# A two-layer decoder on one core: strip rows, first weights, cross attention's mask and the order of the engines changed

## The chip, the cores and the metric

The kernel runs on one core of a Trainium2 chip. The metric is the device time in microseconds of one execution. The engines are PE (TensorE, matrix products), DVE (VectorE), ACT (ScalarE), POOL (GpSimd) and SP (SyncE), which here only issues transfers. Each works through its own list of instructions in a fixed order; semaphores tie them together.

## The reference, cut to what matters

`x` is [16, 128, 128] (images, tokens, features), `ctx` is of the same shape, all float32. Seven steps follow, each closed by a layer norm of x plus the step's result:

```python
x = _layernorm(x + _L0_attn_ref(x, ...))            # stage L: 16 heads, relative positions
x = _layernorm(x + _L0_xattn_ref(x, ctx, ctx))      # stage R: decayed linear attention
x = _layernorm(x + _L0_ffn_ref(x, ...))             # stage F: FP4-quantised gated FFN
x = _layernorm(x + _L1_attn_ref(x, ...))            # stage A: 64 heads of width 1, causal
x = _layernorm(x + _L1_xattn_ref(ctx, ctx, x, mask, ...))   # stage X: 16 heads
x = _layernorm(x + _L1_ffn_ref(x, ...))             # stages M (16-head attention) and E (8 experts)

# _L1_xattn_ref, the mask:
energy = jnp.einsum('nqhd,nkhd->nhqk', q, k)
combined = mask + window                             # window: 0 where |i - j| <= 64, else -inf
energy = jnp.where(combined == 0, jnp.float32(-1e+20), energy)
attn = jax.nn.softmax(energy / jnp.sqrt(jnp.float32(E)), axis=-1)
```

## The kernel before, in words

**Pairs and stages.** The 16 images go in 8 pairs. A stage of a pair is a chain of steps over the engines (transpose on PE, copy on ACT, product on PE, and so on). In stage L every head score gets two position terms, which 32 groups of position products (L931) make from `queries_by_head` (DVE's `qe` steps, L1422) for eight images at a time; they need q and k of four pairs. Stages L, X and M share the attention steps: DVE spreads the keys by head (L1434), PE makes the scores of 8 heads in two banks (`qk`, L949), DVE takes the minimum per head (L1468), ACT the exponential (L1209), PE transposes (L966) and multiplies with the values (L975). A unit `i` is 8 heads of one image, so a stage has 32 units and 64 banks.

**The order.** `work()` lists every step with a cost in us and what it waits for; `Order` turns it into one list per engine. Among the steps that are ready it takes the one of the lowest rank:

```python
rank[n] = SKEW * pair + (HASTE[at] + EARLY[at][int(pair)] if at >= 0 else 0.0) - way[n]
```

`way` is the longest path of costs from the step to the end, `at` the stage. The lists are fixed when the kernel is built, so an engine whose next step waits runs nothing else. `SLOTS` limits what is in flight: 8 banks of PSUM (T), 3 score buffers in SBUF (S).

**Start.** SP issues the first weights (752.5 KB) in one transfer, then x of pairs 0 to 3, the raw FFN weights, x of pairs 4 to 7 and the small bf16 constants. Everything on PE and DVE waits for the first weights (`loaded1`). The FFN weights are quantised by 15 DVE steps `wq` in three chains and transposed by nine PE steps `wT`.

**Second weights.** They go where position terms lay, so they are loaded once stage L's image 8 is through; contexts and masks follow in the same queue. PE waits for them (`loaded2`) ahead of its first instruction of any of the stages R, A, X, M and E:

```python
if s in "RAXME" and not loads2:
    pe.wait_ge(loaded2, 16)
```

The bias product `bo` 0 (L870) and DVE's decay product wait for them as well.

**Stage A's strip rows.** q and k have one number per head and token, so their product is a PE product of depth 1 a head; to keep float32 accuracy each is split in three bf16 parts (POOL's `ks` for k, DVE's `qs` for q and the row maxima). PE multiplies 9 rows of `KR` with 9 rows of `QR` for a head, in four strips of 32 partitions. The rows get there through DRAM: SP stores the splits in `k_rows` and `q_rows` (two and four transfers), waits for all six, and then loads each row of `QR` and `KR` with its own transfer, three of the latter being rows of ones: 18 transfers of 32 KB. The `dots` steps (L1076 for the causal mask, L1083 for the rows) wait for all 18.

**Stage X's mask.** DVE makes a bf16 mask per image (`cm`, L1450): a large number where window and mask let an entry through, zero elsewhere. PE adds it in PSUM by two products per unit, the identity in bf16 times the mask repeated for four heads (L958). Minimum and exponential read the bank, which is free after the exponential. In stage L DVE adds a position term to the bank and writes the sum to SBUF (`pc`, L1458), which frees the bank at once; minimum and exponential read SBUF.

Of the kernel before, what the change touches and what calls it, by code (L numbers as in the profile page):

```python
# [6 lines left out]
ALU = mybir.AluOpType  # L7
# [8 lines left out]
OCT = 8  # L16
# [14 lines left out]
PAIRS = [(0, 0), (1, 0), (2, 0), (0, 1), (1, 1), (0, 2)]  # L31
ROWS = len(PAIRS) + 3
# [8 lines left out]
FIRST = [("WqT", D), ("WkT", D), ("WvT", D), ("WpkT", D), ("WpqT", D), ("rel", D), ("WoT", D),  # L41
         ("bq", 1), ("bk", 1), ("bpk", 1), ("bpq", 1), ("bvc", 1), ("bo", D),
         ("ident", D), ("anti", D), ("hmask", H), ("kmask", 8), ("ones", D), ("turnmask", QD * RG), ("smask", 4)]
# [20 lines left out]
SKEW = 21.6  # L64
HASTE = [-91.8, -175.3, 49.4, -85.1, -269.5, -61.6, 259.8]
EARLY = [[-189.9, 85.5, -281.3, -25.9, -16, -17.2, 51.2, -20.4],
# [39 lines left out]
def work():  # L106
# [19 lines left out]
    def load(s, k, i, latency, *after):  # L126

        a = add("SP", s, k, i, 0.3, *after)
        return add("DMA", s, k, i, latency, a)
    second = load("setup", "second", 0, 4.0, ("POOL", "L", "ln", OCT))  # L130
    experts = load("setup", "experts", 0, 9.0, ("POOL", "L", "ln", B - 1))
    scaled = {"L": [add("DVE", "setup", "mb", 1, 0.2)], "M": [add("DVE", "setup", "mb", 0, 0.2, second)], "X": []}

    biased = {"X": []}
    for i in range(2):
        a = add("PE", "setup", "bo", i, 0.25, *([] if i else [second]), takes=[("T", ("setup", "bo", i))])
# [9 lines left out]
    rel = [turn("setup", "rel", i, 0.25, 0.16) for i in range(2)]  # L146
# [6 lines left out]
    for n in range(3):  # L153
        for i in range(5):
            a = add("DVE", "setup", "wq", (n, i), 0.72, *quant[-1:])
            quant.append(a)
# [4 lines left out]
    def heads(s, p):  # L161

        pair = (2 * p, 2 * p + 1)
        for j in pair:
            turn(s, "xT", j, 0.12, 0.16, *([("POOL", BEFORE[s], "ln", j)] if s != "L" else []), *second_of(s, j),
# [6 lines left out]
        k = turn(s, "k", p, 0.45, 0.37, *(src + (xT if s == "X" else [])), *order, takes=[("KT", (s, p))])  # L172
# [188 lines left out]
def pair_of(node):  # L361
    eng, s, k, i = node
    if s == "setup":
        return -1.0
# [1415 lines left out]
```

## Time and profile before

| | |
|---|---|
| median of 3 runs | 1004.63 us (1002.16 to 1007.41) |
| profiled execution | 1003.18 us, span in the profile 1001.4 us |
| PE busy | 899.0 us (90%), 8757 products |
| DVE busy | 654.1 us (65%) |
| ACT busy | 678.6 us (68%) |
| POOL busy | 250.9 us (25%) |
| mean granted clock of PE | 0.954 of full speed |

The span is from the first to the last recorded instruction. A busy share is the part of the span in which the engine had an instruction running; an engine that is seldom busy can still be what the others wait for. PE's granted clock has two levels, 1.0 (2.4 GHz) and 0.5 (1.2 GHz); values between are means over a stretch.

### The profile page before, as it was taken

Reading aid. Unit: us, or ns where it says so; the run is one execution under the profiler, and the core shown is the slowest. Engines: PE = TensorE matmul, PEld = TensorE weight load, DVE = VectorE, ACT = ScalarE, POOL = GpSimd, SP = SyncE. Lnnn points to the kernel's source line nnn. Section 1 sums busy time; section 2 is a strip of 40 time slices with the busy share of each in tenths; the row PEclk is TensorE's granted clock in tenths of the full one; section 3 lists DMA queues with packets and bytes.
Section 4 is the critical chain, followed back from the end, with each engine's and each line's share of the span. In section 5 each row is a group of like instructions: output and inputs, shape, how many; then the busy total and the mean of one; then the engine's idle time right before and its main releaser. Section 6 shows DMA issues by size and latency. Waiting matters only on the chain.

```text
span 1001.4 us, 22879 instructions
## 1 busy us (share of the span) xinstructions
PE 899.0 (90%) x8757; PEld 632.4 (63%) x8757; DVE 654.1 (65%) x1643; ACT 678.6 (68%) x1949; POOL 250.9 (25%) x481
## 2 busy tenths in 40 slices
PE   5998899997967597895899999999999999999996
PEld 5996669984755454453555557665755755577775
DVE  6767686668699765667587778773637645464642
ACT  4667796657542583566677787787797788874642
POOL 0000115000317033143314105532213311233232
PEclk9999999999978797799899999999999999999998
DMA  3000000002000103001010000101000100000000
GB/s 102 1 1 1 2 2 2 1 1 72 14 16 11 37 12 111 1 7 36 14 31 19 20 7 18 26 7 37 12 2 12 33 1 2 1 2 7 7 7 11
DMA packets 20668, 17.63 MB, mean 18 GB/s; under 512 B 11152, under 2 KB 19472, under 8 KB 19728
## 3 DMA queue, kind: packets, MB, share of 16 engines
q1 hardware_dynamic: 20560, 16.16, 5.7%
q8 instruction: 71, 1.16, 0.5%
q14 instruction: 37, 0.30, 0.1%
HBM read 12.75 MB, written 3.41 MB: 16 GB/s over the span
## 4 chain that ended last, share of the span: by engine, by line
PE 64%; DVE 16%; ACT 9%; SPq 3%; issue 3%; DMA 2%; POOL 2%; POOLq 0%; DVEq 0%; ACTq 0%
PE ps_T L931 12%; PE ps_T L949 7%; PE ps_T L966 6%; ACT scores L1209 6%; PE ps_T L1143 5%; PE ps_T L1131 5%; PE ps_T L1098 5%; PE ps_T L975 4%; PE ps_T L1076 3%; PE ps_T L1083 2%; DVE least L1468 2%; PE ps_T L946 2%; DVE k_by_head L1434 1%; ACT scores L1233 1%; PE ps_T L958 1%
## 5 line engine op out<-in xcount | busy, mean ns | idle before, releaser
L1275 POOL TENSOR_TENSOR statistics<-statistics,epsilon 128x1 f32<-128x1 f32 x128 | 29.6, 231 | 702.2 <-DVE statistics L1364 702.1
L1233 ACT ACTIVATE scores<-ps_T 128x512 f32<-128x512 f32 x256 | 135.8, 605 | 57.4 <-PE ps_T L1083 56.7
L1209 ACT ACTIVATE scores<-ps_T,least 128x128 f32<-128x128 f32 x512 | 138.8, 404 | 19.5 <-DVE least L1468 19.3
L1213 ACT COPY weightsT<-ps_T 128x512 f32<-128x512 f32 x192 | 105.9, 625 | 27.7 <-PE ps_T L966 27.6
L966 PE MATMUL ps_T<-weights,scores 128*128 128x128 f32 x768 | 111.2, 284 | 8.8 <-ACT scores L1209 6.9
L1434 DVE TENSOR_TENSOR k_by_head<-kT,weights 128x512 f32<-128x512 f32 x96 | 65.8, 699 | 80.5 <-PE ps_T L949 39.3
L949 PE MATMUL ps_T<-k_by_head,qT 64*128 64x512 f32 x384 | 110.1, 651 | 1.2 <-DVE positions L1552 0.6
L966 PEld LDWEIGHTS ps_T<-weights,scores 128*128 128x128 f32 x768 | 87.7, 145 | 30.4 <-issue 16.8
L1199 ACT COPY positions<-ps_T 128x512 f32<-128x512 f32 x128 | 74.9, 585 | 46.1 <-PE ps_T L931 46.1
L1209 ACT ACTIVATE scores<-scores,least 128x128 f32<-128x128 f32 x256 | 79.2, 397 | 9.7 <-DVE least L1468 9.2
L1468 DVE TENSOR_REDUCE least<-ps_T 128x4 f32<-128x512 f32 x128 | 81.5, 679 | 6.3 <-PE ps_T L949 4.0
L1283 POOL TENSOR_SCALAR x<-residual,statistics 128x128 f32<-128x128 f32 x96 | 81.3, 849 | 7.1
L1131 PE MATMUL ps_T<-xT,positions 128*128 128x256 f32 x256 | 77.6, 400 | 3.6 <-ACT positions L1241 1.6
L1276 POOL TENSOR_TENSOR statistics<-statistics,minus_half 128x1 f32<-128x1 f32 x128 | 72.6, 567 | 10.0
L1098 PE MATMUL ps_T<-scores,queries_by_head 128*32 128x512 f32 x512 | 71.8, 633 | 2.5 <-ACT scores L1233 1.9
L1076 PEld LDWEIGHTS ps_T<-consts_bf 32*128 32x128 bf16 x1024 | 30.4, 96 | 68.7 <-issue 60.5
L1508 DVE TENSOR_TENSOR residual<-ps_T,x 128x128 f32<-128x128 f32 x96 | 27.2, 283 | 68.4 <-PE ps_T L1002 28.9
L1244 ACT ACTIVATE positions<-ps_T,positions 128x256 f32<-128x256 f32 x128 | 58.1, 489 | 14.7 <-PE ps_T L1135 11.7
L975 PE MATMUL ps_T<-weightsT,values 128*32 128x128 f32 x1536 | 61.1, 280 | 6.0 <-ACT values L1190 5.2
L1076 PE MATMUL ps_T<-consts_bf 32*128 32x128 bf16 x1024 | 47.2, 225 | 20.7 <-DMA positions<-in_ones_rows 20.2
L931 PE MATMUL ps_T<-queries_by_head,pos_key 128*128 128x128 f32 x512 | 60.0, 280 | 2.5 <-DVE queries_by_head L1422 2.5
L931 PEld LDWEIGHTS ps_T<-queries_by_head,pos_key 128*128 128x128 f32 x512 | 59.2, 196 | 3.2 <-issue 3.1
(219 smaller groups left out, 1746.8 us busy)
## 6 DMA issues: line engine op xcount, KB each, us to landing
positions<-q_rows SPq DMA_DIRECT2D x72, 32.0 KB
positions<-in_experts SPq DMA_DIRECT2D x1, 2048.0 KB, 8.1
q_rows<-positions SPq DMA_DIRECT2D x32, 48.0 KB, 2.1
positions<-k_rows SPq DMA_DIRECT2D x48, 32.0 KB
positions<-in_weights SPq DMA_DIRECT2D x1, 1271.5 KB, 6.0
x<-in_x SPq DMA_DIRECT2D x8, 128.0 KB, 4.5
positions<-in_ctx SPq DMA_DIRECT2D x8, 128.0 KB, 2.2
positions<-in_mask SPq DMA_DIRECT2D x8, 128.0 KB, 2.5
```

Of the source, the lines that this page charges most:

```text
L931: last = mm(o[n // 4][:, S * (n % 4):S * (n % 4) + S], lhsT=(PQ if m else PK)[:, S - 1 - q:2 * S - 1 - q], rhs=QE[:, c % 2, S * n:S * n + ...
L949: last = mm(o[b][:], lhsT=qT[64 * b:64 * b + 64, slot["QT", (s, p)], j % 2, :], rhs=KX[64 * b:64 * b + 64, slot["KX", (s, i)]].rearrange(" ...
L966: last = pe.transpose(o[:, S * n:S * n + S], Sb[:, slot["S", (s, i)], c:c + S], ident)
L975: last = mm(o[32 * quad:32 * quad + 32, 0:S], lhsT=V[:, slot["V", (s, j)], 32 * h:32 * h + 32], rhs=ET[:, slot["ET", (s, i)], S * n:S * n ...
L1076: mm(bank[b][:, :, 32 * n:32 * n + 32], lhsT=causal[r:r + 32, n, :], rhs=identb[r:r + 32, :].unsqueeze(1).to_broadcast([32, 4, 32]), start ...
L1098: last = mm(o[32 * strip:32 * strip + 32, :], lhsT=VZ[:, p % 2, j % 2, RG * strip + c // 4, :], rhs=Sb[:, slot["S", (s, n)], 512 * b:512 * ...
L1131: mm(o[:, 0:2 * S], lhsT=ew1[:, S * f:S * f + S], rhs=pairs(xT[:, slot["XT", (s, p)]]), start=True, stop=False, skip_group_check=True)
L1209: ins = A(dst[:, S * x:S * x + S], src[:, S * x:S * x + S], ACT.Exp, scale=-1.0, bias=least[:, n, 4 * bank + x:4 * bank + x + 1])
L1213: ins = nc.scalar.copy(ET[:, slot["ET", (s, i[0])], 512 * i[1]:512 * i[1] + 512], o[:])
L1233: ins = A(Sb[:, slot["S", (s, i)], 512 * b:512 * b + 512], o[:], ACT.Exp)
L1283: ins = g.tensor_scalar(res if s == "M" else X[:, i, :], res, st[:, n, 6:7], st[:, n, 9:10], ALU.subtract, ALU.mult)
L1468: v.tensor_reduce(least[:, n, 4 * b:4 * b + 4], scores.rearrange("p (h k) -> p h k", h=4), AX.X, ALU.min) \
```

## The change

Strip rows: `k_rows` and `q_rows` in DRAM now hold all nine rows, each split stored as often as it is used, by three transfers each; rows of ones are written to DRAM at the start; each strip of 9 rows is one load, four for keys and four for queries. The key stores are a step of their own (`kst`). First weights: in two transfers, x of pairs 0 to 3 between them, a wait for each. First wait: stage R no longer waits for the second weights on PE; its DVE step does. Mask: `pc` steps in stage X too, no PE products. The planner's costs follow, the quantising of the FFN weights is ranked with pair 1.5 instead of -1, and `SKEW`, `HASTE` and `EARLY` are new.

```diff
-PAIRS = [(0, 0), (1, 0), (2, 0), (0, 1), (1, 1), (0, 2)]
-ROWS = len(PAIRS) + 3
+QUERIES = [(0, 6), (6, 2), (8, 1)]
+KEYS = [(0, 3, 0), (6, 2, 1), (8, 1, 2)]
+ROWS = 9
+LOADS = 16 * 2 * RG
...
+FIRST = [("ident", D), ("WqT", D), ("rel", D), ("WpkT", D), ("bq", 1), ("bpk", 1), ("hmask", H),
+         ("WkT", D), ("anti", D), ("WpqT", D), ("WvT", D), ("WoT", D), ("bk", 1), ("bpq", 1), ("bvc", 1), ("bo", D),
+         ("kmask", 8), ("ones", D), ("turnmask", QD * RG), ("smask", 4)]
...
-SKEW = 21.6
-HASTE = [-91.8, -175.3, 49.4, -85.1, -269.5, -61.6, 259.8]
-EARLY = [[-189.9, 85.5, -281.3, -25.9, -16, -17.2, 51.2, -20.4],
-         [-370.6, -358.1, 105.8, -162.7, -107.6, 53.1, 390.8, 92.5],
-         [-72, 64, 85.7, 77.8, 62.2, 78.4, -223.8, 153.3],
-         [-262.3, -211.3, 8.6, 101.6, 110.9, 91.7, -230, -398.3],
-         [-254.3, -50.6, 126.5, -420.4, -121.7, -460.8, 54.6, 27],
-         [-320.8, 155.8, -179.1, -789.4, 301.2, 310.3, 53.8, 460.7],
-         [-36.5, 51, 42.2, 40, 38.9, 102.8, 667.7, 194.8]]
+SKEW = 21.1
+HASTE = [-236.9, -197.8, 9, -25.6, -124.8, -82.2, 291.1]
+EARLY = [[-315.6, 42.2, -183.9, -26.7, 2.1, 26.9, 10, 7.2],
+         [-795.4, -430, 76.5, -217.4, -88.5, 162.6, 303.6, -22.7],
+         [-147.6, 150.1, 132.6, 125.8, 100.5, 173.4, -327.8, 123.4],
+         [-988.2, -98.8, -117.8, -80.1, 132, 70.9, 27.3, -396.9],
+         [-869.9, -246.1, 11.6, -246.5, -46, -623.2, -55.2, -84.9],
+         [-890.3, 123.5, -258.6, -927.9, 291.7, 259.6, -51.8, 593.7],
+         [-68.9, -38.5, 16.5, 273.7, -23.5, 38.9, 710.8, 79.7]]
...
+    w0, w1, raw = (add("DMA", "setup", n, 0, at) for n, at in (("w0", 3.0), ("w1", 6.3), ("raw", 7.6)))
+    rows = [add("DMA", "setup", "x", p, 3.6 + 0.5 * p + 2.5 * (p > 3)) for p in range(NP)]
...
-                qk = add("PE", s, "qk", i, {"L": 2.03, "X": 1.5, "M": 1.06}[s], q, kx, *(first_score if s == "L" else []),
+                qk = add("PE", s, "qk", i, {"L": 2.03, "X": 1.06, "M": 1.06}[s], q, kx, *(first_score if s == "L" else []),
...
-        rows = add("SP", "A", "rows", p, 9.0, ks, d2, *([("PE", "A", "dots", 16 * (p - 1) - 1)] if p > 1 else []),
+        kst = add("SP", "A", "kst", p, 1.7, ks)
+        sent = add("SP", "A", "rows", p, 8.5, kst, d2, *([("PE", "A", "dots", 16 * (p - 1) - 1)] if p > 1 else []),
...
     if s == "setup":
-        return -1.0
+        return 1.5 if k in ("wq", "wT", "bo") else -1.0
...
-            sp.dma_start(wt1[:], t["weights1"]).then_inc(loaded1, 16)
+            n0 = c1["WkT"][0]
+            sp.dma_start(wt1[:, 0:n0], t["weights1"][:, 0:n0]).then_inc(loaded0, 16)
             for p in range(4):
                 sp.dma_start(X[:, 2 * p:2 * p + 2, :], rows("x", p)).then_inc(x_loaded[p], 16)
+            sp.dma_start(wt1[:, n0:n1], t["weights1"][:, n0:n1]).then_inc(loaded1, 16)
...
+                elif k == "kst":
+                    h = p % 2
+                    rows_of = t["k_rows"][h].rearrange("n g x -> g n x")
...
+                    for row, n, split in KEYS:
+                        sp.dma_start(rows_of[:, row:row + n], kpart[:, split:split + 1].to_broadcast([128, n, S])).then_inc(k_stored, 16)
...
+                    for row, n in QUERIES:
+                        sp.dma_start(rows_of[:, row:row + n], qsplits[:, 0:n]).then_inc(q_stored, 16)
...
+                    for rows_of, dst, sem_, n in ((t["k_rows"][h], KR[h], k_stored, 48 * (p + 1)), (t["q_rows"][h], QR[h], q_stored, 48 * (p + 1))):
+                        sp.wait_ge(sem_, n)
+                        src = rows_of.rearrange("n (j r c) x -> r n j (c x)", j=2, r=RG)
+                        for r in range(RG):
+                            sp.dma_start(dst[32 * r:32 * r + ROWS].rearrange("n (j f) -> n j f", j=2), src[r]).then_inc(qk_rows_loaded[h], 16)
...
-                if s in "RAXME" and not loads2:
+                if s in "AXME" and not loads2:
...
-                    if s == "X":
-                        for due in sigs["cm_ready"].due(pe, ("X", "cm", j)):
-                            pe.wait_ge(*due)
-                        for b in range(2):
-                            mm(o[b][:], lhsT=ident16, rhs=cmasks[:, j % 2, :].unsqueeze(1).to_broadcast([128, 4, S]),
-                               start=False, stop=True, skip_group_check=True).then_inc(T.full_of(uses[b]), 1)
...
+                    if s == "X":
+                        for due in sigs["cm_ready"].due(dve, (s, "cm", j)):
+                            dve.wait_ge(*due)
+                        v.tensor_tensor(Sb[:, slot["S", (s, i)], 512 * b:512 * b + 512].rearrange("p (h k) -> p h k", h=4),
+                                        T.tile(use)[:].rearrange("p (h k) -> p h k", h=4),
+                                        cmasks[:, j % 2, :].unsqueeze(1).to_broadcast([128, 4, S]), ALU.add).then_inc(T.free_of(use), 1)
+                        return
```

## Rows read from the trace of the kernel before

**Rows 1.** The page's 40 slices (25 us each): PE and its clock.

```profile
PE   5998899997967597895899999999999999999996
PEclk9999999999978797799899999999999999999998
```

**Rows 2.** Windows of the stages; the first line names the columns.

```profile
core 0: us, PE busy (x) PEld busy (x) DVE busy (x) ACT busy (x) POOL busy (x), PEclk, DMA share, GB/s
230.00:510.00 280.00, 219.08 (x2091) 141.88 (x2087) 200.86 (x555) 158.98 (x490) 87.66 (x164) 0.87 0.11 32
510.00:900.00 390.00, 380.19 (x4191) 237.60 (x4190) 246.57 (x661) 314.17 (x939) 111.66 (x220) 1.00 0.05 13
```

**Rows 3.** Waits of PE, for whom: total us, times, longest us.

```profile
PE ps_T L1076 <- DMA positions<-in_ones_rows: 20.2, 3, 7.7
PE ps_T L893 <- DMA x<-in_x: 6.5, 1, 6.5
PE ps_T L893 <- issue: 5.1, 1, 5.1
```

**Rows 4.** Windows of the start, columns as in rows 2.

```profile
0.00:6.51 6.51, 0.00 (x0) 0.03 (x1) 0.15 (x1) 1.47 (x2) 1.37 (x9) 1.00 0.73 225
6.51:18.96 12.45, 8.57 (x37) 6.99 (x38) 9.88 (x26) 6.54 (x21) 0.00 (x0) 0.99 0.28 86
...
2.00:3.00 1.00, 0.00 (x0) 0.00 (x0) 0.00 (x0) 0.19 (x1) 0.00 (x0) 1.00 0.49 138
3.00:4.00 1.00, 0.00 (x0) 0.00 (x0) 0.00 (x0) 0.00 (x0) 0.00 (x0) 1.00 1.00 403
```

**Rows 5.** Timeline of the start: start us, us, instruction, [idle before, releaser].

```profile
8.24 0.55 DVE L1346 TENSOR_REDUCE block_scales<-weightsT 128x24 f32<-128x384 f32 x1 [3.02 <-DMA weightsT<-in_raw]
...
18.96 3.28 PE L931 MATMUL ps_T<-queries_by_head,pos_key 128*128 128x128 f32 x14 [2.46 <-DVE queries_by_head L1422]
```

**Rows 6.** Timeline around the first steps of stage R, and their window.

```profile
250.29 0.66 PE L893 MATMUL ps_T<-weights,x 128*128 128x128 f32 x2 [5.10 <-issue]
...
256.53 0.38 PE L870 MATMUL ps_T<-positions 128*1 128x128 f32 x2
...
254.70 0.29 DVE L1508 TENSOR_TENSOR residual<-ps_T,x 128x128 f32<-128x128 f32 x1 [6.67 <-PE ps_T L1002]
...
250.00:260.00 10.00, 8.57 (x63) 7.13 (x63) 4.67 (x11) 6.91 (x24) 2.23 (x3) 0.79 0.07 18
```

**Rows 7.** Timeline of pair 1's strip rows, on SP's queue and on PE.

```profile
372.35 2.54 SPq L825 DMA_DIRECT2D q_rows<-positions  x4
376.37 0.54 SPq L832 DMA_DIRECT2D positions<-q_rows  x1
...
385.35 0.50 SPq L837 DMA_DIRECT2D positions<-in_ones_rows  x1
...
389.12 0.61 PE L1076 MATMUL ps_T<-consts_bf 32*128 32x128 bf16 x8 [5.61 <-DMA positions<-in_ones_rows]
```

**Rows 8.** Windows within stage A, columns as in rows 2.

```profile
350.00:360.00 10.00, 9.84 (x171) 6.67 (x165) 2.32 (x9) 9.84 (x28) 3.02 (x6) 1.00 0.01 3
...
389.00:411.00 22.00, 20.25 (x173) 10.39 (x173) 13.33 (x33) 9.56 (x20) 3.06 (x6) 0.50 0.17 70
```

**Rows 9.** The chain at one mask pair; window of all mask products from 520 us.

```profile
486.15 0.55 PE ps_T L958 x2
...
520.00:900.00 380.00, 14.52 (x48) 2.72 (x48) 1.00 0.05 13
```

**Rows 10.** Groups of instructions by form: count, busy us, mean ns, idle before.

```profile
L958 PE MATMUL ps_T<-positions 128*128 128x512 bf16 x64 | 19.8, 392 | 0.0
L1458 DVE TENSOR_TENSOR scores<-ps_T,positions 128x512 f32<-128x512 f32 x64 | 41.0, 678 | 0.2 <-PE ps_T L949 0.2
L1209 ACT ACTIVATE scores<-ps_T,least 128x128 f32<-128x128 f32 x512 | 138.8, 404 | 19.5 <-DVE least L1468 19.3
L1209 ACT ACTIVATE scores<-scores,least 128x128 f32<-128x128 f32 x256 | 79.2, 397 | 9.7 <-DVE least L1468 9.2
```

More of the change, by code:

```diff
@@ L126, in load @@
     def load(s, k, i, latency, *after):
-        a = add("SP", s, k, i, 0.3, *after)
+        a = add("SP", s, k, i, 0.5, *after)
         return add("DMA", s, k, i, latency, a)
-    second = load("setup", "second", 0, 4.0, ("POOL", "L", "ln", OCT))
+    w0, w1, raw = (add("DMA", "setup", n, 0, at) for n, at in (("w0", 3.0), ("w1", 6.3), ("raw", 7.6)))
+    rows = [add("DMA", "setup", "x", p, 3.6 + 0.5 * p + 2.5 * (p > 3)) for p in range(NP)]
+    second = load("setup", "second", 0, 6.0, ("POOL", "L", "ln", OCT))
     experts = load("setup", "experts", 0, 9.0, ("POOL", "L", "ln", B - 1))
-    scaled = {"L": [add("DVE", "setup", "mb", 1, 0.2)], "M": [add("DVE", "setup", "mb", 0, 0.2, second)], "X": []}
+    scaled = {"L": [add("DVE", "setup", "mb", 1, 0.2, w0)], "M": [add("DVE", "setup", "mb", 0, 0.2, second)], "X": []}
     biased = {"X": []}
     for i in range(2):
-        a = add("PE", "setup", "bo", i, 0.25, *([] if i else [second]), takes=[("T", ("setup", "bo", i))])
+        a = add("PE", "setup", "bo", i, 0.25, *([w1] if i else [second]), takes=[("T", ("setup", "bo", i))])
         biased["L" if i else "M"] = [add("DVE", "setup", "bo", i, 0.2, a)]
@@ L154, in work @@
         for i in range(5):
-            a = add("DVE", "setup", "wq", (n, i), 0.72, *quant[-1:])
+            a = add("DVE", "setup", "wq", (n, i), 0.72, raw, *quant[-1:])
             quant.append(a)
@@ L261, in work @@
             until("XT", ("R", p), a)
-            d = add("DVE", "R", "s", j, 0.21, a)
+            d = add("DVE", "R", "s", j, 0.21, a, second)
             until("T", ("R", "s", j), d)
@@ L307, in work @@
             j = i // US
-            a = add("PE", "A", "dots", i, 0.55, rows, *([("PE", "A", "dots", i - 1)] if i else []),
+            a = add("PE", "A", "dots", i, 0.52, sent, *([("PE", "A", "dots", i - 1)] if i else []),
                     takes=[("T", ("A", "dots", (i, b))) for b in range(2)] + [("S", ("A", i))])
@@ L370, in pair_of @@
         return i[0] // 16
-    if k in ("q", "k", "xq", "hq", "qkA", "ks", "qs", "rows", "vz", "rt", "rt2", "ctx", "mask", "out") or (s, k) in (("A", "v"), ("E", "cT")):
+    if k in ("q", "k", "xq", "hq", "qkA", "ks", "qs", "kst", "rows", "vz", "rt", "rt2", "ctx", "mask", "out") or (s, k) in (("A", "v"), ("E", "cT")):
         return i
@@ L536, in by_exponential @@
     def by_exponential(use):
-        return use[1] == "qk" and use[0] != "L"
+        return use[1] == "qk" and use[0] == "M"
     def tile(self, use):
@@ L1206, in take @@
                     dst = Sb[:, n, 512 * bank:512 * bank + 512]
-                    src = dst if s == "L" else T.tile((s, "qk", (i, bank)))
+                    src = dst if s in "LX" else T.tile((s, "qk", (i, bank)))
                     for x in range(4):
@@ L1442, in do @@
                     dve.wait_ge(mask_loaded[p % 2], 16 * (p // 2 + 1))
-                    if not units:
-                        v.tensor_copy(ident16, ident)
-                        units.append(True)
                     if i > 1:
-                        for due in T.filled(dve, (s, "qk", (2 * i - 3, 1))):
+                        for due in T.taken(dve, *[(s, "qk", (2 * i - 3, b)) for b in range(2)]):
                             dve.wait_ge(*due)
```

116 lines of the change are left out of this document (54 added, 62 removed).

## The prediction

> **What bounds the kernel now.** I read the busy shares in 40 slices first [rows 1]: PE is at nine or ten tenths almost everywhere, except in the first slice and in slices 9 to 20, where the clock row dips too. The table by stage says how much [rows 2]. From 510 to 900 us PE is busy 380.2 of 390 us at full clock, with DVE at 246.6 (63%) and ACT at 314.2 (81%): there PE sets the pace, and a product taken from it is time. From 230 to 510 us PE is busy 219.1 of 280 (60.9 idle) at a mean clock of 0.87, DVE 200.9 (72%). Here the first pairs run through stages R, F and A, the backlog of stage L runs dry, and the order of every engine is fixed, so one late input stops everything behind it.
>
> The waits of PE name those inputs [rows 3]: 20.2 us in three waits at `dots` for the last strip rows, 5.1 us in one at a transpose ("issue": the profile shows no releaser), 6.5 us at the start for x. PE idles 102 us in all (1001.4 less 899.0), so the change reaches for the largest named pieces. Two kinds of gain count: a PE instruction that goes, and a PE wait that goes while DVE and ACT are also standing. A PE wait beside a busy DVE may only be deferred.
>
> **Start: first weights in two transfers, quantising moved back.** Now PE starts at 6.51 and its first position product at 18.96; it is idle 6.51 + (12.45 - 8.57) = 10.4 us before that [rows 4]. DVE stands until raw lands at 8.24, because the quantising of the FFN weights is ahead in its order, and PE then waits 2.46 us for the first `qe` [rows 5]. After the change PE's first transpose needs 530 of 1505 columns, 265 of 752.5 KB, so 487 KB leave the queue ahead of x. At 403 KB a us [rows 4] that is 1.2 us: 5.3 at the latest. At the earliest, 265 and x's 128 KB by the rates of the second to the fourth us (138 and 403 GB/s) are there at about 3.6. I take 4.5, the middle: 2 us. Of the 3.9 us of gaps between 6.51 and 18.96, the 2.5 behind `qe` lose their cause when the quantising stands behind it, but the chain x, its copy, q, `qe` stays: half, 2 us. The k products, wT transposes and the other quantising steps aren't saved; they move beside the position products. Sum 4 us. Bounds 1 (the latest start, gaps as they are) and 7 (3.6 and no gaps).
>
> **Looser first wait.** PE stops for 5.10 us, waiting for the second weights, and resumes at 250.29 with two R transposes, and DVE stands for 6.67 us behind it [rows 6]. Those transposes read x and the identity alone. Queued behind them are L's last transposes, products and outputs, until the second bias product at 256.53 [rows 6], which does need the second weights: 6.2 us of PE time at a mean clock of 0.79 [rows 6], 4.9 at full. With the wait gone from R's transposes this work runs while the weights land, and 0.2 us are left before the bias product: 4.9 us gained. Bounds: 0, if the new order puts the bias product or a context transpose (it waits for a transfer queued behind the weights) first, so that the same wait is met one instruction later; 5.1, if it puts them later. DVE's decay product gets its own wait for the same weights; it comes later than both, so it costs nothing, and behind it on DVE would stand L's last additions.
>
> **Strip rows.** Now a pair's rows take four query stores, a landing, 18 loads of 32 KB one by one, and a landing. For pair 1 that is 372.35 to 389.12, 16.8 us, of which the loads' issues are 9.5 [rows 7]. After: three query stores; then four key loads, issued while the query stores land, because the key stores have their own step and semaphore; four query loads; a landing. The trace has no store of 768 pieces. By the count of transfers three take 1.9 us (four take 2.54); by the count of 256-byte pieces (1152 against four times 192) 3.8 us. The landing of the stores, 1.5 us, is covered by four key loads at 0.52 (2.1 us); four query loads 2.1; last landing 3.3, from 385.85 to 389.12 [rows 7]. Together 9.4 to 11.3 us, 5.5 to 7.4 us less; I take 6.6, somewhat nearer the few-transfers end, since a load's issue took about 0.5 us for 4 pieces and one of the stores 0.64 for 192. Of the three waits (7.7 the longest, 5.6, and so 6.9 [rows 3, 7]) 1.1, 0 and 0.3 us are left: 18.8 us gone. If one of them stood beside a busy DVE, its PE time is only deferred: lower bound 12, without the longest; upper 19.9.
>
> SP issues 14 transfers a pair (6 stores, 8 loads) instead of 24; mask, context, experts and output transfers stand behind them and can only come earlier. The `kst` step is one more place where SP waits for POOL's key split, with the query step queued behind it; SP waited for that split first before, too. Two transfers of ones join the start, last in the queue, and nothing needs them until the first rows.
>
> **Clock.** After the second wait PE is busy 20.25 us at a granted clock of 0.50: 10.1 us of work lost. Between 350 and 360 us, in the same kind of work, the clock was 1.00 [rows 8], so these products don't themselves keep it down. Whether it rises once the wait is gone the trace can't say: half, 5 us; bounds 0 and 10.
>
> **Cross attention's mask.** 64 PE products of 128x512 go. On the path a pair of them takes 0.55 us [rows 9], so 32 x 0.55 = 17.6 us; the grouped row has 19.8 us busy for the 64 [rows 10], the upper bound. 48 of the 64 are in 520:900 [rows 9], where PE is the bound. Lower bound 8, if half of the time turns into waits for ACT, at 81% there.
>
> DVE gains 64 additions of a PSUM tile and a bf16 mask into SBUF. Stage L's own additions are the same form, 0.678 us: 43.4 us [rows 10]. The 48 in the PE-bound stage are 32.5 us on an engine with 143 us idle there [rows 2]: DVE goes from 63% to 72%, and PE's other work covers the longer chain of each unit; were that cover gone, all 32.5 would show. In exchange the PSUM bank is freed after the addition instead of after a minimum and four exponentials (1.6 us), so PE is held less for banks; I count nothing for it. The 16 before 520 us are 10.8 us where DVE is at 72% on average and full in stretches: I charge half, 5.4 (bounds 0 and 10.8). The exponentials now read SBUF, 0.397 against 0.404 us from PSUM [rows 10]: no change.
>
> The Trainium skill, "VectorE: DVE Perf Modes", section The TRN2 errata, speaks against this edit. It gives ScalarE 224 fixed cycles from SBUF and 172 from PSUM, at 1.2 GHz 0.043 us more for each of 256 exponentials, an estimate of 11 us on ACT. If all of it showed, the sum would be 11 us smaller. The two forms in this kernel don't show it, and the measurement decides.
>
> **New order.** Every engine's order comes from ranks, and the constants are new. The clearest move is that pair 0 is ranked earlier: in R -370.6 becomes -795.4, in A -262.3 becomes -988.2, in X -254.3 becomes -869.9, in M -320.8 becomes -890.3. Pair 0 then brings X, M and E work sooner, which could fill the holes of 230:510, and takes engines from L's backlog, which fills them now. The trace of before can't price it. Zero, with -15 (a quarter of the 60.9 idle us filled) and +61 (as much again opened) as ends.
>
> **Sum.** 4 + 4.9 + 18.8 + 5 + 17.6 - 5.4 = 44.9 us. The profiled execution took 1003.18 us (span 1001.4 and 1.8 around it); 958.3 comes out. The median of the three runs stands 1.45 higher: 960.
>
> **Rivals.**
> A. Waits only deferred: the longest strip wait isn't gained, the clock stays low, the start gives 2. 2 + 4.9 + 12 + 17.6 - 5.4 = 31.1 us: 974. For it: DVE at 72% over the stage means full in stretches. Against: behind the start of R and the second strip wait other engines stand too.
> B. The order fills holes too: 15 us more, 945. For it: its planner now knows when weights and x land. Against: a pair's chain through F and A is serial on DVE.
> C. DVE becomes the bound of X: all 43.4 us exposed instead of 5.4: 998. Against: it has 143 us idle where PE is full.
> D. The other side: pair 0's rush uses up the backlog of L, and the next pairs meet the serial DVE chain of F and A alone. Price: the holes of 230:510 once more, 61 us of PE idle: 1021. It ends slower once more than 50 us open (44.9 and a margin of 5). For it: 60.9 us of holes now [rows 2]. Against: the new ranks bring X and M work of pair 0 at the same time.
>
> **How the numbers follow.** What a measurement here can tell from no change is about 0.5%, 5 us. Forecast (950 to 968) 0.42; A (968 to 984) 0.23; B (935 to 950) 0.20; C 0.08, half of it within 0.5%; D 0.07, of it 0.01 within and 0.05 slower. Faster 0.90, same 0.05, slower 0.05. Leaving out C, D and the lower edge of B gives 938 to 984.
>
> **What the profile after would show.** PE's first product near 4.5 us and the first position product near 13 to 15 us; no wait of 5 us at R's first transposes; waits of `dots` for the strip loads under 2 us each, first query store to first `dots` about 9 to 11 us; no identity-by-mask product, PE busy near 875 us; DVE near 697 us; granted clock in slices 12 to 19 above 0.9. I would be wrong if PE idle between 230 and 510 us stays at 60 us with other names on the waits, if DVE is at nine tenths beyond 510 us, or if the query stores take 4 us and more to issue.

## The result and the profile after

The changed kernel takes 957.18 us (median of 4 runs, 954.65 to 961.88), the kernel before, run beside it, 1003.39 us (4 runs, 999.9 to 1007.41). The ratio is 0.9544, interval 0.9489 to 0.9598: 45.8 us less by the ratio. Its profiled execution took 958.51 us (span 956.6); the working gave 958.3. The forecast was 960. But that is luck in part: two of its terms were each off by about the whole gain and cancelled; the experiments below show which.

PE is busy 874.9 us (91%), DVE 689.0 (72%), ACT 685.3 (72%), mean granted clock 0.976. The page's 40 slices, against [rows 1]:

```profile
PE   6999999999977787899899898999999999989996
...
PEclk9999999999988996899999999999999999999998
```

The holes of slices 9 to 20 are fewer, not gone: PE still reads 7 in slices 12, 13, 14 and 16, and the clock 8, 8, 6 and 8 in slices 12, 13, 16 and 17. Slice 16 is 359 to 383 us (a slice is 23.9 us here), behind the strip rows of pair 1. The stages, against [rows 2], with the same columns:

```profile
230.00:510.00 280.00, 242.91 (x2597) 152.44 (x2595) 230.80 (x632) 188.05 (x549) 103.19 (x193) 0.93 0.16 37
510.00:900.00 390.00, 370.29 (x3888) 242.22 (x3885) 269.46 (x722) 316.79 (x949) 116.11 (x221) 1.00 0.07 14
```

PE's idle time in the first stretch went from 60.9 to 37.1 us, and its clock from 0.87 to 0.93. Busy time times clock, the work in us at full clock, went from 190.6 to 225.9. In the second stretch PE is a little less busy than before (19.7 us idle, before 9.8). Waits of PE (for whom: total us, times, longest us), against [rows 3]:

```profile
...
PE ps_T L979 <- ACT weightsT L1226: 6.2, 7, 3.0
PE ps_T L979 <- ACT scores L1222: 4.6, 11, 0.7
...
PE ps_T L880 <- DMA weights<-in_weights: 3.6, 1, 3.6
...
PE ps_T L951 <- DVE pos_query L1408: 3.0, 1, 3.0
...
PE ps_T L925 <- DMA weights<-in_weights: 1.8, 1, 1.8
...
PE ps_T L1089 <- DMA positions<-q_rows: 0.3, 1, 0.3
```

The wait of `dots` for strip rows is 0.3 us in all, 20.2 before. The 5.1 us at R's first transposes is gone. The start, against [rows 5], on PE:

```profile
3.58 0.79 PE L880 MATMUL ps_T<-weights 128*128 128x128 f32 x2 [3.58 <-DMA weights<-in_weights]
...
9.09 1.22 PE L925 MATMUL ps_T<-xT,weights 128*128 128x256 f32 x2 [1.79 <-DMA weights<-in_weights]
...
11.62 4.76 PE L925 MATMUL ps_T<-xT,weights 128*128 128x256 f32 x12
...
19.91 3.81 PE L951 MATMUL ps_T<-queries_by_head,pos_key 128*128 128x128 f32 x32 [2.98 <-DVE pos_query L1408]
```

PE begins 2.9 us earlier and the first position product comes 0.95 us later than before (18.96). The start of stage R, against [rows 6]:

```profile
240.81 0.38 PE L911 MATMUL ps_T<-weights,x 128*128 128x128 f32 x2
241.33 0.38 PE L888 MATMUL ps_T<-positions 128*1 128x128 f32 x2
```

The transposes and the second bias product follow without a gap, at 241.33 instead of 256.53. The strip rows of pair 1 on SP's queue, against [rows 7]:

```profile
350.98 1.43 SPq L833 DMA_DIRECT2D k_rows<-positions  x3
352.45 1.54 SPq L840 DMA_DIRECT2D q_rows<-positions  x3
354.04 3.12 SPq L853 DMA_DIRECT2D positions<-k_rows  x4
357.20 3.07 SPq L853 DMA_DIRECT2D positions<-q_rows  x4
```

From the first query store to the last load issued are 7.8 us. `dots` no longer stop at their end, so this trace doesn't show when the rows have landed. DVE's additions and the exponentials, against [rows 10]:

```profile
L1470 DVE TENSOR_TENSOR scores<-ps_T,positions 128x512 f32<-128x512 f32 x64 | 40.6, 681 | 0.2 <-PE ps_T L969 0.2
...
L1222 ACT ACTIVATE scores<-scores,least 128x128 f32<-128x128 f32 x512 | 157.3, 394 | 29.9 <-DVE least L1485 29.6
...
L1222 ACT ACTIVATE scores<-ps_T,least 128x128 f32<-128x128 f32 x256 | 70.2, 403 | 4.5 <-DVE least L1485 4.5
```

### The profile page after: what moved, and what is told of

It reads as the page before. It is cut to its first block, busy times and chain, and to the rows that moved or that the text cites. A ratio compares the mean times of both kernels' runs of the same rounds, so it can differ in the third digit from the quotient of the medians.

```text
span 956.6 us, 22832 instructions
## 1 busy us (share of the span) xinstructions
PE 874.9 (91%) x8693; PEld 618.9 (65%) x8693; DVE 689.0 (72%) x1706; ACT 685.3 (72%) x1949; POOL 251.3 (26%) x481
## 4 chain that ended last, share of the span: by engine, by line
PE 63%; DVE 16%; ACT 15%; issue 3%; DMA 1%; POOL 1%; SPq 1%; POOLq 0%; DVEq 0%; ACTq 0%
PE ps_T L951 12%; ACT scores L1222 10%; PE ps_T L969 7%; PE ps_T L979 6%; PE ps_T L1156 6%; PE ps_T L1111 5%; PE ps_T L1144 5%; PE ps_T L988 4%; PE ps_T L1089 2%; PE ps_T L925 2%; PE ps_T L966 2%; ACT weightsT L1226 2%; PE ps_T L1096 2%; DVE scores L1475 2%; DVE least L1485 2%
## 5 line engine op out<-in xcount | busy, mean ns | idle before, releaser
L1222 ACT ACTIVATE scores<-scores,least 128x128 f32<-128x128 f32 x512 | 157.3, 394 | 29.9 <-DVE least L1485 29.6
L1246 ACT ACTIVATE scores<-ps_T 128x512 f32<-128x512 f32 x256 | 135.3, 603 | 43.8 <-PE ps_T L1096 43.5
L979 PE MATMUL ps_T<-weights,scores 128*128 128x128 f32 x768 | 114.3, 285 | 17.7 <-ACT weightsT L1226 6.2
L979 PEld LDWEIGHTS ps_T<-weights,scores 128*128 128x128 f32 x768 | 86.6, 144 | 48.3 <-issue 18.9
L969 PE MATMUL ps_T<-k_by_head,qT 64*128 64x512 f32 x384 | 106.2, 635 | 2.2 <-ACT scores L1222 1.3
L1485 DVE TENSOR_REDUCE least<-scores 128x4 f32<-128x512 f32 x128 | 80.8, 676 | 0.0
L1144 PE MATMUL ps_T<-xT,positions 128*128 128x256 f32 x256 | 73.9, 388 | 1.6 <-ACT positions L1254 0.9
L1222 ACT ACTIVATE scores<-ps_T,least 128x128 f32<-128x128 f32 x256 | 70.2, 403 | 4.5 <-DVE least L1485 4.5
L1111 PE MATMUL ps_T<-scores,queries_by_head 128*32 128x512 f32 x512 | 69.2, 611 | 2.4 <-ACT scores L1246 2.1
L1156 PE MATMUL ps_T<-positions 128*128 128x128 f32 x512 | 59.8, 275 | 0.0
```

The source lines that it names most:

```text
L969: last = mm(o[b][:], lhsT=qT[64 * b:64 * b + 64, slot["QT", (s, p)], j % 2, :], rhs=KX[64 * b:64 * b + 64, slot["KX", (s, i)]].rearrange(" ...
L979: last = pe.transpose(o[:, S * n:S * n + S], Sb[:, slot["S", (s, i)], c:c + S], ident)
L1111: last = mm(o[32 * strip:32 * strip + 32, :], lhsT=VZ[:, p % 2, j % 2, RG * strip + c // 4, :], rhs=Sb[:, slot["S", (s, n)], 512 * b:512 * ...
L1144: mm(o[:, 0:2 * S], lhsT=ew1[:, S * f:S * f + S], rhs=pairs(xT[:, slot["XT", (s, p)]]), start=True, stop=False, skip_group_check=True)
L1156: last = mm(o[:, 0:D], lhsT=HID[:, f, S * (i % 2):S * (i % 2) + S], rhs=ew2[:, D * f:D * f + D], start=False, stop=f == NF - 1)
L1222: ins = A(dst[:, S * x:S * x + S], src[:, S * x:S * x + S], ACT.Exp, scale=-1.0, bias=least[:, n, 4 * bank + x:4 * bank + x + 1])
```

## The experiments

"Old lists" are the lists per engine that the planner made for the kernel before; the code edits are put into them by hand. Kernels named b_ are the kernel before with something added, those named a_ the changed kernel with something undone. In the ratio 0.01 is 10 us. PE's busy and idle time (span less busy) and its mean granted clock are from the one profiled execution of each. Where two kernels have the same products, I read a difference in PE's busy time as the clock's: busy time times clock then stays about the same (844.8 in b_nomask, 844.9 in b_mask), but only to about 1% (857.6 before, 864.3 in b_strips). The ratio, not the median, compares rows, since the kernel before ran beside each group.

| kernel | median us | ratio to before (interval) | PE busy | PE idle | clock |
|---|---|---|---|---|---|
| before (profile shown ahead) | | 1 | 899.0 | 102.4 | 0.954 |
| b_wait | 997.96 | 0.9944 (0.9915 to 0.9972) | 897.5 | 97.1 | 0.957 |
| b_strips | 982.22 | 0.9781 (0.9744 to 0.9817) | 891.0 | 88.9 | 0.970 |
| b_three | 979.77 | 0.9732 (0.9696 to 0.9768) | 894.8 | 83.1 | 0.965 |
| b_nomask | 993.48 | 0.9861 (0.9820 to 0.9901) | 880.0 | 112.3 | 0.960 |
| b_mask | 1032.36 | 1.0279 (1.0236 to 1.0322) | 899.8 | 134.4 | 0.939 |
| b_all | 1013.25 | 1.0072 (1.0044 to 1.0100) | 897.5 | 113.7 | 0.947 |
| a_oldorder | 997.70 | 0.9897 (0.9851 to 0.9944) | 901.0 | 100.1 | 0.948 |
| changed kernel | 957.18 | 0.9544 (0.9489 to 0.9598) | 874.9 | 81.7 | 0.976 |
| a_thin | 956.59 | 0.9501 (0.9458 to 0.9544) | 876.3 | 82.2 | 0.974 |
| a_oldstrips | 977.77 | 0.9736 (0.9708 to 0.9764) | 881.7 | 92.8 | 0.964 |
| a_pemask | 992.75 | 0.9884 (0.9854 to 0.9914) | 897.0 | 94.1 | 0.966 |
| b_constants | 1021.97 | 1.0170 (1.0142 to 1.0199) | 910.3 | 108.7 | 0.944 |
| a_start | 956.89 | 0.9538 (0.9507 to 0.9570) | 874.4 | 80.0 | 0.975 |

The kernel before had medians of 1003.86, 1007.55 and 1004.46 us beside them.

**b_wait: the looser wait alone, in the old lists.**

```diff
-                if s in "RAXME" and not loads2:
+                if s in "AXME" and not loads2:
```

> The kernel before with one edit: PE waits for the second weights ahead of stages A, X, M and E, no longer ahead of R; the order of every engine is that of before. Theory of the forecast (the work queued behind R's first transposes hides the landing): 4.9 us less, ratio 0.995, and no PE wait of 5 us near 250 us. Rival (the wait is met again a few instructions later, or the time is given back at the first strip wait, which has its own cause): 0 to 1 us, ratio 0.999 to 1.000, with the longest strip wait grown by what was gained.

0.9944: 5.6 us less, for a term of 4.9. The wait of 5 us is not in its profile, and PE's idle time is 5.3 us less. What the wait held up was really saved, not deferred.

**b_strips: the strip rows alone, in the old lists.** The edit is the `kst` and `rows` part of the diff shown ahead.

> The kernel before with the new strip rows alone (key stores and query stores by three transfers each, ones written at the start, eight loads a pair); the key stores stand at the head of the old step, the order of every engine is that of before. Theory of the forecast: the three waits of PE for strip loads fall from 20.2 us to about 1.4, and the clock stays up over part of what follows: 18.8 + 5 = 24 us less, ratio 0.976. Rival (the waits are only deferred, the first because DVE is busy beside it): 12 us less, ratio 0.988, with other PE waits behind DVE grown by the rest, and granted clock still 0.5 from 389 us on.

0.9781: 22.0 us less. One wait line, one window (its columns as in rows 2), and pair 1's transfers and first `dots`:

```profile
PE ps_T L1085 <- DMA positions<-q_rows: 6.1, 3, 2.9
```

```profile
300.00:400.00 100.00, 80.76 (x881) 51.32 (x881) 83.94 (x237) 57.88 (x166) 37.72 (x72) 0.91 0.18 47
```

```profile
362.50 1.47 SPq L833 DMA_DIRECT2D q_rows<-positions  x3
364.01 3.12 SPq L846 DMA_DIRECT2D positions<-k_rows  x4
367.17 3.45 SPq L846 DMA_DIRECT2D positions<-q_rows  x4
...
374.99 0.40 PE L1085 MATMUL ps_T<-consts_bf 32*128 32x128 bf16 x8 [2.89 <-DMA positions<-q_rows]
```

The three waits for strip rows fell from 20.2 to 6.1 us, 14.1 less; PE's idle time fell by 13.5. Pair 1 takes 12.5 us from the first query store to `dots` (16.8 before). The other 8.0 us are PE's busy time, 899.0 to 891.0 with the same 8757 products, which I read as the clock. From 300 to 400 us it is 0.91; in the kernel before that stretch shows:

```profile
300.00:400.00 100.00, 74.47 (x777) 48.45 (x775) 72.58 (x207) 49.86 (x140) 38.26 (x72) 0.82 0.14 43
```

**b_three: strips, first weights in two transfers and looser wait together, in the old lists, mask left on PE.**

> The kernel before with strip rows, first weights in two transfers and looser wait, mask still by PE, order as before. If the three edits add up: 22 (strips, as measured) + 5.6 (wait, as measured) + 2 to 4 (start) = 30 to 32 us less, ratio 0.969. Rival (the start gives nothing in this order, because DVE's first steps still wait for the raw FFN weights, which now come later in the queue): 27 us less or fewer, ratio 0.973 or more.

0.9732. The product of b_wait and b_strips is 0.9726, so the first weights in two transfers added nothing that shows (b_three's interval is 3.6 us to either side). The quantising is still ahead in DVE's list here.

**b_nomask: PE's mask products dropped and nothing in their place.** Cross attention runs unmasked.

```diff
-                        for b in range(2):
-                            mm(o[b][:], lhsT=ident16, rhs=cmasks[:, j % 2, :].unsqueeze(1).to_broadcast([128, 4, S]),
-                               start=False, stop=True, skip_group_check=True).then_inc(T.full_of(uses[b]), 1)
```

> The kernel before without PE's 64 mask products and without any mask addition elsewhere (cross attention is computed unmasked; DVE still makes the masks); order as before. It prices PE's part of the mask edit alone. Theory of the forecast: 17.6 us less, ratio 0.9825. With the 28.5 us that the whole mask edit cost in this order, DVE's additions would then be worth 46 us, all of their busy time and more. Rival (PE's products were hidden in this order, behind waits for ACT): under 8 us less, ratio above 0.992, and DVE's additions cost about 35.

0.9861: 14.0 us less, for 17.6. PE's busy time fell by 19.0 us and its idle time rose by 9.9: some of what PE saved it then waited, 3.1 of it ahead of the strip rows (23.3 us in all, 20.2 before).

**b_mask: the mask by DVE, alone, in the old lists.** Each addition is put just ahead of its minimum in DVE's list; an image's mask step (`cm`) waits in that list until the additions of the image two ahead of it are done.

```diff
+        if step[0:2] == ("X", "qk"):
+            todo.append(("X", "pc", step[2]))
...
-                    if s == "L":
+                    if s in "LX":
```

> The kernel before with the mask of cross attention added by DVE, no PE products for it; DVE's list of before with each new addition just ahead of its minimum, all other lists as before. Theory of the forecast: PE's 17.6 us go, 5.4 us of DVE's 43.4 show: 12 us less, ratio 0.988; DVE busy near 697 us, PE near 881. Rival (DVE sets the pace of stage X in this order): 43.4 us exposed instead of 5.4, so 26 us more, ratio 1.026. Second rival (freed banks help as well): 17 us and more less, ratio 0.983 or lower.

1.0279: 28 us slower. With b_nomask's 0.9861 the additions alone cost 0.0418, 42 us, of 41.6 us that DVE's busy time grew (654.1 to 695.7). That is rival C's price. Where it shows is at PE's transposes of the scores (L972, in b_nomask L959), which come behind addition, minimum and exponential of their unit. Of PE's waits, first b_nomask, then b_mask:

```profile
PE ps_T L959 <- ACT scores L1202: 8.5, 15, 2.5
```

```profile
PE ps_T L972 <- ACT scores L1215: 12.1, 19, 2.5
...
PE ps_T L972 <- ACT weightsT L1219: 6.1, 5, 1.8
...
PE ps_T L972 <- DVE positions L1587: 3.8, 2, 2.5
PE ps_T L972 <- DVE positions L1498: 3.5, 1, 3.5
```

All rows of that line together are 9.6 us in b_nomask and 31.8 in b_mask, and PE's idle time in all grew by 22.1 (112.3 to 134.4). It is the same with b_three and b_all: 7.5 and 30.9. In the chain of work that ended last, DVE's share is 19% in b_nomask and 27% in b_mask. Rival C's reason, DVE full through stage X, is not what the profile shows on the mean. Two windows of b_mask, and the kernel before in the same:

```profile
400.00:500.00 100.00, 73.90 (x671) 45.23 (x665) 72.96 (x168) 61.73 (x183) 27.93 (x52) 0.87 0.05 12
...
800.00:900.00 100.00, 87.84 (x895) 53.61 (x896) 61.30 (x153) 79.64 (x230) 20.69 (x41) 0.95 0.03 8
```

```profile
400.00:500.00 100.00, 82.48 (x769) 47.99 (x765) 66.46 (x164) 61.98 (x198) 31.92 (x58) 0.89 0.06 15
800.00:900.00 100.00, 97.76 (x980) 61.60 (x977) 53.43 (x133) 85.48 (x274) 21.52 (x43) 1.00 0.01 1
```

(The second stretch is not the same work in both: one kernel is 33 us longer.) Over 100 us DVE is at 73% and 61% while PE stands for 26 and 12 us. Over a few us it can be full: from 410.4 to 419 it is busy 8.22 of 8.60. The timeline of DVE and PE there:

```profile
412.34 0.68 DVE L1463 TENSOR_TENSOR scores<-ps_T,positions 128x512 f32<-128x512 f32 x1
...
413.05 0.69 DVE L1478 TENSOR_REDUCE least<-scores 128x4 f32<-128x512 f32 x1
413.66 0.68 DVE L1463 TENSOR_TENSOR scores<-ps_T,positions 128x512 f32<-128x512 f32 x1
...
414.98 0.68 DVE L1463 TENSOR_TENSOR scores<-ps_T,positions 128x512 f32<-128x512 f32 x1
...
416.87 1.12 DVE L1498 SCALAR_TENSOR_TENSOR positions<-ps_T,weights,positions 128x128 f32<-128x128 f32 x3
...
418.05 1.33 PE L972 MATMUL ps_T<-weights,scores 128*128 128x128 f32 x5 [3.54 <-DVE positions L1498]
```

Four additions, of 0.68 us each (the first at 411.02), stand in DVE's list ahead of the sum over stage A's strips (L1498), and PE, whose next instruction waits for that sum, idles 3.54 us. Each addition moves what stands behind it in DVE's list by 0.68 us: the minimum and exponential of its own unit, and steps of other stages as here. The two ways aren't priced apart; the waits above name ACT for somewhat over half and DVE for most of the rest. Of the 41.9 us between the spans of b_nomask and b_mask, PE's idle time is 22.1 and its busy time 19.8, with the same products, at a lower mean clock (0.960 to 0.939).

**b_all: all four code edits in the old lists.**

> All four edits of the code (strip rows, first weights in two transfers, looser wait, mask by DVE) with the order of the kernel before, mask additions inserted ahead of their minima. Theory of the forecast (the new order is worth nothing by itself): about 46 us less, the whole of the change, ratio 0.955. Rival (the order is what turns the freed time into time, because a list made for other costs wastes it): 30 us less or fewer, ratio 0.970 or more, the remaining 15 us being the order's.

1.0072: 7 us slower than before. On top of b_three the mask edit costs 34 us. So the four code edits together lose without a new order.

**a_oldorder: the changed kernel with the old `SKEW`, `HASTE` and `EARLY`.** The planner makes new lists with the new costs and ranks, by the old constants.

```diff
-SKEW = 21.1
+SKEW = 21.6
...
-         [-795.4, -430, 76.5, -217.4, -88.5, 162.6, 303.6, -22.7],
+         [-370.6, -358.1, 105.8, -162.7, -107.6, 53.1, 390.8, 92.5],
...
```

> The changed kernel with the old SKEW, HASTE and EARLY: the planner knows the new steps and costs and writes its own lists, but the ranks are those of before. Theory 1 (the lists had to be written anew for the mask's additions, and any list whose planner knows them does): near the changed kernel, 960 to 975 us, ratio to before 0.957 to 0.972. Theory 2 (it is the new constants, with pair 0 ahead, that fill the holes): near the old lists with all edits, 995 us or more, ratio 0.99 or more.

0.9897. Planning again gives 17.5 us over b_all; the planner then knows the additions, but also the other new costs, the landing times at the start and the new rank of the quantising, and no run parts these. The constants give the other 35 us (0.9897 to 0.9544). Windows 230:510 and 510:900 of b_three, b_all and a_oldorder, in this order:

```profile
230.00:510.00 280.00, 238.79 (x2401) 152.10 (x2403) 219.42 (x602) 175.29 (x531) 94.29 (x175) 0.89 0.15 35
510.00:900.00 390.00, 378.88 (x4015) 241.80 (x4015) 237.71 (x651) 310.46 (x932) 115.16 (x225) 1.00 0.07 15
```

```profile
230.00:510.00 280.00, 232.87 (x2301) 150.30 (x2301) 226.19 (x599) 177.13 (x530) 88.65 (x166) 0.88 0.14 35
510.00:900.00 390.00, 357.00 (x3837) 225.17 (x3839) 259.62 (x665) 306.59 (x883) 104.12 (x206) 0.97 0.07 15
```

```profile
230.00:510.00 280.00, 236.50 (x2236) 149.55 (x2234) 233.95 (x623) 170.78 (x514) 91.58 (x174) 0.87 0.14 35
510.00:900.00 390.00, 359.51 (x3897) 224.66 (x3896) 244.46 (x641) 304.58 (x890) 105.97 (x204) 0.97 0.07 15
```

With the additions and without the new constants PE is idle 33.0 and 30.5 us in 510:900, where b_three is idle 11.1. The changed kernel has 19.7 there at clock 1.00, and 242.9 us of PE busy at 0.93 in the first stretch: the new constants do both.

**a_thin: the changed kernel with additions over 8 of the 128 columns of each head.** Cross attention's other scores are left as they were in the buffer.

```diff
...
-                                        cmasks[:, j % 2, :].unsqueeze(1).to_broadcast([128, 4, S]), ALU.add).then_inc(T.free_of(use), 1)
+                                        cmasks[:, j % 2, 0:8].unsqueeze(1).to_broadcast([128, 4, 8]), ALU.add).then_inc(T.free_of(use), 1)
```

> The changed kernel with stage X's additions made for 8 of 128 columns of each head only (the rest of the scores is stale, so the attention of X is not computed): about 0.5 us less for each of 64, 32 us of DVE's time, all lists and waits as in the changed kernel. Theory of the forecast (hidden where PE is the bound, half of the early ones shows): 4 to 8 us less than the changed kernel, 950 to 953 us. Rival (DVE's time is fully exposed in the new order too, and the order won its time elsewhere): 30 us less, near 927 us.

```profile
L1470 DVE TENSOR_TENSOR scores<-ps_T,positions 128x32 f32<-128x32 f32 x64 | 8.8, 181 | 4.9 <-PE ps_T L969 4.9
```

0.9501 against 0.9544. 31.8 us of the additions are gone, and 4 us show by the ratios, 0.6 by the medians; the intervals overlap, and even their far ends are only 14 us apart. In the new lists most of the additions' time is covered. (The steps and their waits are still there, 0.18 us each; it is their length that was taken.)

**a_pemask: the changed kernel with the mask back on PE, in code and in the planner's costs; new constants.** **b_constants: the kernel before with nothing but the new constants.**

```diff
-                        last.then_inc(T.full_of(uses[b]), 1)
+                        if s != "X":
+                            last.then_inc(T.full_of(uses[b]), 1)
+                    if s == "X":
+                        for due in sigs["cm_ready"].due(pe, ("X", "cm", j)):
+                            pe.wait_ge(*due)
```

> The changed kernel with the mask back on PE, in code and in the planner's costs, and with the new constants, so the lists are written anew. If the mask edit is itself what pays, as the forecast's 12 us: 969 us, ratio to before 0.966. If constants fit only the costs they were chosen with: 985 us or more, ratio 0.98 or more, although the edit undone here cost 34 us in the old lists. If DVE's additions are a loss in any order: 950 us or less.

> The kernel before with the new SKEW, HASTE and EARLY and nothing else. Theory 1 (the new constants are a better set whatever the costs: pair 0 ahead fills the holes of 200 to 500 us): 15 to 30 us less, ratio 0.970 to 0.985. Theory 2 (constants fit only the step costs they were chosen with, and lists from any other pairing are some 20 to 40 us worse): 20 us or more slower, ratio 1.02 or more.

0.9884 and 1.0170 (1.02 or more was expected of b_constants). The new constants are not a better order in themselves: on the old code they cost 17 us, and with the mask on PE the kernel is slower than b_three, which has the old ones. The crossed versions lose: old code with new constants 17 us against its own, new code with old constants (a_oldorder) 35 us against its own. So a price for "the mask on DVE" and one for "the order" can't be had apart from each other; they can for one given set of lists only.

**a_oldstrips: the changed kernel with the strip rows of before.** The `kst` step goes, and the 24 transfers a pair are back.

> The changed kernel with the old strip rows (six stores, 18 loads a pair) in the new lists, the step of the key stores left empty. Theory of the forecast (the strips' 22 us hold in the new lists too): 979 us, ratio to before 0.976, with PE waits for strip loads of 15 us and more. Rival (the new lists put other work before the first products of a pair, so the strips were no longer late): within 8 us of the changed kernel, 965 us or less.

```profile
PE ps_T L1082 <- DMA positions<-in_ones_rows: 14.7, 4, 4.9
```

0.9736: the strips are worth 19 us in the new lists too, as waits of 14.7 against 0.3 us, and PE's busy time is 6.8 us longer at a mean clock of 0.964 against 0.976. This term holds in either set of lists.

**a_start: the changed kernel with the landing times of the trace (3.4, 8.9 and 10.3 us) in the planner, and each first position product waiting only for its own table.**

```diff
-    w0, w1, raw = (add("DMA", "setup", n, 0, at) for n, at in (("w0", 3.0), ("w1", 6.3), ("raw", 7.6)))
+    w0, w1, raw = (add("DMA", "setup", n, 0, at) for n, at in (("w0", 3.4), ("w1", 8.9), ("raw", 10.3)))
...
-                    for due in sigs["pos_ready"].due(pe, ("setup", "pos", 0), ("setup", "pos", 1)):
+                    for due in sigs["pos_ready"].due(pe, ("setup", "pos", m)):
```

> The changed kernel with the landing times of the first weights' rest and of the raw weights in the planner as its trace has them (8.9 and 10.3 us instead of 6.3 and 7.6), and PE's first position products waiting for their own position table only. The lists then differ at 54 places of PE's 1343, all at the start: the FFN weights' transposes go behind the first position products. Theory (the start gave nothing because quantising and its transposes still stood ahead of the first position product): that product starts 2 to 3 us earlier than 19.9, and the whole gains 1 to 3 us, ratio to before 0.951 to 0.953. Rival (the chain of q, slowed by the landing of the rest and by PE's low clock, sets it alone): no change, 0.954.

```profile
15.64 3.81 PE L951 MATMUL ps_T<-queries_by_head,pos_key 128*128 128x128 f32 x32 [0.27 <-DVE queries_by_head L1435]
21.68 4.53 PE L951 MATMUL ps_T<-queries_by_head,pos_key 128*128 128x128 f32 x25 [2.23 <-DVE queries_by_head L1435]
```

0.9538: no change that shows, though the 1 to 3 us expected lie within the interval too, so the run doesn't decide between theory and rival. The first position product comes 4.3 us earlier, and 2.2 us of it are lost to the next wait for `qe`, behind quantising steps on DVE. The granted clock from 15.6 to 25 us is 0.89, where the changed kernel has 1.00, and from 25 to 50 us 0.97 against 1.00. From 25 to 75 us PE is busy 49.8 of 50 us, so PE sets the pace there, not DVE. The first score step of stage L starts at 79.1 us against 80.8 (79.4 in the kernel before); whether those 1.7 us reach the end is below what the runs can tell.

## Why the forecast held, and which steps failed

Measured with the old lists: the three transfer and wait edits 27 us less, the mask edit on top 34 us more; then planning again 17.5 less and the constants 35 less. In ratios 0.0268 - 0.0340 + 0.0175 + 0.0353 = 0.0456, the 45.8 us. The terms of the looser wait, the strip rows and the clock were near, and for the forecast's reasons; that the whole came out right is luck, since the errors of the mask and of the order, in opposite directions, were each as large as the gain. By terms:

- **Strip rows and clock (18.8 + 5): right in mechanism, sizes near.** 22.0 measured in b_strips, 14.1 of it in the waits and, as I read the busy time, 8 in the clock. The transfers' term was 4.7 us too high: pair 1 takes 12.5 us and not 9.4 to 11.3, since each of the new loads took 0.77 to 0.86 us to issue and not 0.52, and the landing 4.4 us after the end of the last issue (374.99 less 370.62) and not 3.3. The stores were cheaper than either bound, 1.47 to 1.54 us for three. The clock's term, a half by choice, was too low.
- **Looser wait (4.9): right,** 5.6 in b_wait. The new order didn't move the same wait one instruction later.
- **Start (4): wrong, nothing of it shows** (b_three 0.9732 against 0.9726 for the product of the other two). PE's first product at 3.58 us beat the 4.5, but the forecast took the k half of the weights as there in time. It now lands at about 9 us, behind x, and PE waits 1.8 us for it; the position tables then come late (2.98 us at 19.91), and twelve q and k products took 4.76 us. Forecast 13 to 15 us for the first position product, measured 19.91. In a_start, with the order mended by 4.3 us at that product, 1.7 us are left at stage L's first score step and none that shows at the end.
- **Mask (17.6 - 5.4 = 12.2 less): wrong for the edit in the given lists, which is 28 us slower.** The PE part is 14.0. The step that failed is "PE's other work covers the longer chain of each unit". I priced DVE by its share of busy time (63%); but in a fixed list an added step delays whatever is listed behind it, also where the engine has idle time on the mean, and PE waited 22.2 us longer for the transposes of the scores alone. All of the 42 us were exposed.
- **New order (0, ends -15 and +61): wrong, it is 53 us less** (b_all, 1.0072, to the changed kernel, 0.9544), far beyond its end of -15. Mask and order together are 18.9 us less (0.9732 to 0.9544), where 12.2 were forecast: the mask on top of b_three missed by 46 us (34 more, not 12.2 less), the order by 53 the other way, and the two cancel but for 7. The transfers, waits and the clock together were forecast at 32.7 and measured at 27. So 44.9 stood for 45.8.
- **Which rival:** none by its time. C's price is real in the old lists, and the new lists take it back; what a_thin leaves of it (4 us by the ratios, 0.6 by the medians) fits the 5.4, and no cost at all as well. B had the right sign for the order: PE's idle time in 230:510 is 37.1 us, against 41.2 in b_three, with the mask now on DVE. D, pair 0's rush, opened no holes there; but the same constants on the old code cost 17 us (b_constants), so its mechanism can't be dismissed for other code.
- **ScalarE from SBUF (0): right.** The exponentials take 394 ns from SBUF and 403 from PSUM, as before. The rule of the Trainium skill, "VectorE: DVE Perf Modes", section The TRN2 errata, by which SBUF would be dearer, isn't borne out by this trace.
- **Signs named ahead:** PE busy 874.9 (875 forecast), DVE 689 (697), no identity product, no 5 us wait, strip waits under 2: as forecast. First query store to first `dots` was 12.5 us in b_strips and not 9 to 11. First position product, and clock above 0.9 in slices 12 to 19 (the page reads 8 in slices 12, 13 and 17, and 6 in slice 16): not. None of the three signs of being wrong came: PE was idle 37 us and not 60, DVE stayed under nine tenths, the query stores took 1.5 us. DVE's 8 us under the forecast are no cheaper additions: they take 681 ns each, in b_mask 680. Busy time counts an instant at which two instructions overlap once, and the 64 come to 40.6 us there, in b_mask to 43.5.

What stays open: which of the single constants matters, and by which steps; how the 53 us of the order split between new costs, new rank of the quantising and constants beyond a_oldorder's 17.5 and 35; and why the start's gain gets lost behind its next wait.

## What to carry to other kernels

When every engine runs a fixed list, an added instruction can cost its full time until the lists are planned with it, however idle its engine is on average (here 42 us for 64 additions at 65% busy); so measure an edit in the old lists and in new ones, and don't judge an order by putting it on other code. The strip rows, whose late landing stopped PE, were worth about the same in both sets of lists (22 and 19 us). PE's idle time can cost twice, once as waiting and once as clock. A total that comes out right is no proof of its terms.

## What the runs showed of the hardware

- The issue of a store didn't grow with its pieces: three query stores of 6, 2 and 1 rows (1152 pieces of 256 bytes) took 1.47 to 1.54 us together, four with 192 pieces each 2.54 [rows 7]. A load did grow: 0.77 to 0.86 us for one strip of 72 KB, about 0.5 for 32 KB [rows 7].
- More waiting of PE came with a lower clock. Between b_nomask and b_mask, with the same 8693 products, 22.1 us more of idle time came with 19.8 us more of busy time, the mean granted clock 0.939 against 0.960.
- Twelve products of 128x256 took 2.75 us in the kernel before and 4.76 in the changed one, 0.23 and 0.40 us each, and the clock column reads 1.00 for both stretches. The lines of the kernel before that answer to those of 9.09 and 11.62:

```profile
12.86 0.41 PE L875 MATMUL ps_T<-weights,scores 128*128 128x128 f32 x2 [1.42 <-DVE scores L1359]
...
13.44 2.75 PE L905 MATMUL ps_T<-xT,weights 128*128 128x256 f32 x12
```

In the changed kernel PE stood for 1.79 us before 9.09, in the kernel before for 1.42 us before 12.86. The kernel before has slow ones too, a little earlier: four such products at 8.25 us took 1.91 us, 0.48 each. So in the first microseconds the clock column doesn't tell how fast products run here; the durations do. What made them slow isn't shown.
